# A chunked recurrence on 128 lanes of 64 steps instead of 256 lanes of 32

## The edit

Chunks have 64 steps, so there are 32 per batch and 128 lanes, in two groups of 64. A first pass, a `sweep` of its own named "warm", runs only the last 32 steps of each chunk from a zero state; then two sweeps of 64 steps follow. Before, each sweep had 32 steps and there were four of them. All tiles that hold a group's state have 64 columns in place of 128. The token order in SBUF follows the lanes: the partition holds 64 consecutive tokens of one lane, loaded with one transfer per part where there were two, and the projection behind the recurrence reads its spans from a layout without the group index.

```diff
-STEPS = 32
+STEPS = 64
 CHUNKS = L // STEPS
 LANES = B * CHUNKS
 GL = LANES // 2
-SWEEPS = 4
+WARM, SWEEPS = 32, 2
...
-            xv = k["in_x"].rearrange("(g p t) d -> p t g d", g=2, p=GL)
-            xs = X[:].rearrange("p (t g) d -> p t g d", g=2)
-            PS = STEPS // PARTS
+            xv = k["in_x"].rearrange("(p t) d -> p t d", p=LANES)
             for c in range(PARTS):
-                for g in range(2):
-                    sp.dma_start(xs[:, c * PS:(c + 1) * PS, g, :], xv[:, c * PS:(c + 1) * PS, g, :]).then_inc(x_in[c], 16)
+                sp.dma_start(X[:, c * PT:(c + 1) * PT, :], xv[:, c * PT:(c + 1) * PT, :]).then_inc(x_in[c], 16)
...
-        xv = k["in_x"].rearrange("(g p q j) d -> p g q j d", g=2, p=GL, j=4)
-        x1v = k["x1"].rearrange("(g p q j) d -> p g q j d", g=2, p=GL, j=4)
-        one = lambda v, i, u: v[:, u % 2, bass.ds(i * 2 + u // 2, 1), :, :].rearrange("p q j d -> p (q j) d")
-        states = hist.rearrange("p m (q j g l) -> p m q g j l", j=4, g=2, l=GL)
-        span = lambda q, g: states[:, :, bass.ds(q, 1), g, :, :].rearrange("p m q j l -> p m (q j) l")
+        xv = k["in_x"].rearrange("(p q j) d -> p q j d", p=LANES, j=4)
+        x1v = k["x1"].rearrange("(p q j) d -> p q j d", p=LANES, j=4)
+        one = lambda v, i, u: v[:, bass.ds(i * SLOTS + u, 1), :, :].rearrange("p q j d -> p (q j) d")
+        states = hist.rearrange("p m (q j l) -> p m q j l", j=4, l=LANES)
+        span = lambda i, u: states[:, :, bass.ds(i * 2 + u, 1), :, :].rearrange("p m q j l -> p m (q j) l")
...
-                nc.vector.tensor_copy(both[:, i, :, :].rearrange("p g (q j) -> p q g j", j=4),
-                                      s1[n][:].rearrange("p (q g j) -> p q g j", g=2, j=4)).then_inc(ordered, 1)
+                nc.vector.tensor_copy(both[:, i, :], s1[n][:]).then_inc(ordered, 1)
...
+            sweep(nc, k, "warm", 1, first=STEPS - WARM)
             sweep(nc, k, "sweep", SWEEPS)
             look_at_defect(nc, k)
```

More of the change, by code:

```diff
@@ L142, in _ @@
             for c in range(PARTS):
-                vec.wait_ge(x_in[c], 32)
+                vec.wait_ge(x_in[c], 16)
                 for t in range(c * PT, (c + 1) * PT):
@@ L456, in project_states @@
         s1 = {n: sb(f"st1_{n}", [P, TILES]) for n in ("a", "b", "c", "d", "e", "var", "root")}
-        both = sb("both", [P, 2, 2, TILES // 2])
+        both = sb("both", [P, 2, TILES])
         s1["mean"], s1["rstd"] = sb("st1_mean", [P, TILES]), sb("st1_rstd", [P, TILES])
@@ L482, in _ @@
             for u in range(SLOTS):
-                sp.dma_start(x1[:, u, :, :], xv[:, u % 2, u // 2, :, :]).then_inc(x_in[u], 16)
+                sp.dma_start(x1[:, u, :, :], xv[:, u, :, :]).then_inc(x_in[u], 16)
             with sp.Fori(0, SPANS // SLOTS - 1) as i:
@@ L495, in _ @@
                 sp.wait_ge(x1_ready, SPANS - SLOTS + u + 3)
-                sp.dma_start(x1v[:, u % 2, SPANS // 2 - 2 + u // 2, :, :], x1[:, u, :, :]).then_inc(x1_out[u], 16)
+                sp.dma_start(x1v[:, SPANS - SLOTS + u, :, :], x1[:, u, :, :]).then_inc(x1_out[u], 16)
             sp.wait_ge(ordered, 2)
-            sp.dma_start(k["stats"].rearrange("i (g p t) -> p i g t", g=2, p=GL), both[:]).then_inc(stored, 16)
+            sp.dma_start(k["stats"].rearrange("i (p t) -> p i t", p=LANES), both[:]).then_inc(stored, 16)
             sp.wait_ge(stored, 16)
```

## The program it belongs to

```python
# x: (4, 2048, 256) float32
xn = _layernorm(x)
decay_factor = sigmoid(decay); one_minus = 1 - decay_factor
z = sigmoid(einsum('bld,ed->ble', xn, Wg) + bg)
def step(h, inp):
    x_t, z_t = inp
    error = x_t - (h @ Wr.T + br)
    h_new = decay_factor * h + one_minus * (z_t * error)
    return (h_new, h_new)
_, ys = scan(step, zeros((4, 256)), (xn, z))
x = x + einsum('bld,ed->ble', layernorm_affine(ys), Wo) + bo
x = x + ffn(_layernorm(x))   # attention + top-2 of 8 experts
```

## The kernel as it stood

| | |
|---|---|
| time, median of 3 (lowest to highest) | 2886.01 us (2885.52 to 2887.48) |
| profiled execution, its own time | 2884.22 us |
| its span | 2882.4 us |
| mean granted TensorE clock | 0.977 |
| busy: PE, DVE, ACT, POOL | 94%, 40%, 81%, 11% |
| start state of the sweeps written (L300), first and last | 114.5 and 349.3 us |
| sweep matmuls (L328), records and busy | 2048, 270.5 us |
| sweep additions on GpSimd (L360) | 512, 242.5 us |
| sweep scaling on ScalarE (L336) | 528, 182.4 us |

### One profiled run, no edit

How to read it: one execution, slowest core, us unless ns; L and a number is a source line. 1 busy time by engine, 2 the same in 40 slices (tenths; PEclk the granted TensorE clock), 3 DMA queues, 4 the chain that set the end, 5 groups by cost and what they waited for, 6 DMA issues and landing times.

```text
span 2882.4 us, 49735 instructions
## 1 busy us (share of the span) xinstructions
PE 2714.7 (94%) x17696; PEld 1273.8 (44%) x17696; DVE 1166.8 (40%) x2469; ACT 2341.0 (81%) x3176; POOL 318.8 (11%) x564
## 2 busy tenths in 40 slices
PE   5888888599999999999999999999999999999999
PEld 2577776443333334533333345333333453333333
DVE  7777778652222223622222236222222362222222
ACT  2577774279999997699999976999999769999998
POOL 0377773300000001000000000000000010000000
PEclk9999998799999999999999999999999999999999
DMA  3000003680404002804040019040400181404000
GB/s 121 4 0 0 0 0 137 208 187 1 57 1 71 1 16 72 204 2 57 1 71 1 10 59 217 8 57 1 71 1 8 41 225 19 57 1 56 1 8 23
DMA packets 78293, 149.51 MB, mean 52 GB/s; under 512 B 9816, under 2 KB 39768, under 8 KB 73368
## 3 DMA queue, kind: packets, MB, share of 16 engines
q1 hardware_dynamic: 78104, 146.96, 22.7%
HBM read 95.35 MB, written 51.45 MB: 51 GB/s over the span
## 4 chain that ended last, share of the span: by engine, by line
PE 77%; DVE 3%; ACT 1%; issue 0%; DVEq 0%
PE att_pv_ps L1045 34%; PE att_s_ps L1034 24%; PE att_x_ps L1066 14%; PE pr_q_ps L766 2%; PE att_x_ps L1054 1%; PE pr_v_ps L775 1%; DVE pr_piece L875 1%; PE pr_xT_ps L747 1%; DVE pr_peaks L877 0%; ACT att_probs L1100 0%; ACT pr_piece L806 0%; DVE xt L832 0%; PE pr_xT_ps L762 0%; ACT xt L791 0%; PE att_pv_ps L1071 0%
## 5 line engine op out<-in xcount | busy, mean ns | idle before, releaser
L1100 ACT ACTIVATE att_probs<-att_s_ps 128x1024 f32<-128x1024 f32 x2048 | 1932.3, 1037 | 184.7 <-PE att_s_ps L1034 184.7
L1045 PE MATMUL att_pv_ps<-att_probs,values 128*17 128x512 f32 x8192 | 1035.9, 600 | 0.0
L1034 PE MATMUL att_s_ps<-qst,kst 50*128 50x512 f32 x4096 | 761.4, 449 | 2.0 <-ACT att_probs L1100 1.1
L1034 PEld LDWEIGHTS att_s_ps<-qst,kst 50*128 50x128 f32 x4096 | 321.7, 186 | 755.3 <-ACT att_probs L1100 637.5
L1138 DVE TENSOR_TENSOR att_biased<-att_x_ps,att_bpair 128x512 f32<-128x512 f32 x256 | 177.0, 691 | 1101.7 <-PE att_x_ps L1066 1092.3
L1066 PE MATMUL att_x_ps<-att_wp,xt 128*128 128x512 f32 x1536 | 427.1, 413 | 0.0
L1045 PEld LDWEIGHTS att_pv_ps<-att_probs,values 128*17 128x17 f32 x8192 | 162.0, 96 | 422.9 <-issue 348.8
L1066 PEld LDWEIGHTS att_x_ps<-att_wp,xt 128*128 128x128 f32 x1536 | 269.0, 188 | 140.8 <-issue 95.0
L328 PE MATMUL sweep_pred<-state,wr 128*128 128x128 f32 x2048 | 270.5, 287 | 46.5 <-DVE state L313 27.8
L328 PEld LDWEIGHTS sweep_pred<-state,wr 128*128 128x128 f32 x2048 | 246.7, 197 | 71.0 <-DVE state L313 50.9
L360 POOL TENSOR_TENSOR sweep_free<-sweep_kept,drive 128x128 f32<-128x128 f32 x512 | 242.5, 502 | 182.0 <-ACT sweep_kept L336 182.0
(11 more groups left out here) (139 smaller groups left out, 1128.3 us busy)
## 6 DMA issues: line engine op xcount, KB each, us to landing
pieces<-pr_piece SPq DMA_DIRECT2D x64, 512.0 KB, 3.9
qst<-pieces SPq DMA_DIRECT2D x72, 256.0 KB
kst<-pieces SPq DMA_DIRECT2D x72, 256.0 KB
xy<-in_x SPq DMA_DIRECT2D x16, 512.0 KB, 7.8
proj_x<-in_x SPq DMA_DIRECT2D x16, 512.0 KB, 4.6
x<-proj_x SPq DMA_DIRECT2D x16, 512.0 KB, 3.3
acc<-x SPq DMA_DIRECT2D x16, 512.0 KB, 5.6
att_wpair<-in_wexp SPq DMA_DIRECT2D x16, 512.0 KB, 24.9
```

Source lines behind the costliest of these rows:

```text
L1034: ins = nc.tensor.matmul(s_ps[:, u % BANKS, h, :], kst[rows, g % 2, pair, kt * P:(kt + 1) * P], qst[rows, g % 2, pair, it * SPAN:(it + 1) ...
L1045: ins = nc.tensor.matmul(pv_ps[32 * h:32 * h + VC, :], values[:, kt, g * GH + h, :], probs[:, (2 * key + h // 2) % SLOTS_OF_PROBS, h % 2, ...
L1100: nc.scalar.activation(probs[:, u % SLOTS_OF_PROBS, :, :], s_ps[:, u % BANKS, :, :], ACT.Exp, scale=HD ** -0.5).then_inc(a["exp_done"].sem, 1)
```

## Timing with the edit

The edit cost 8.3% of the run time.

The changed kernel takes 3125.62 us (median of 4, 3122.67 to 3128.15) against 2885.77 us before on the same chip: a ratio of 1.0831, 95% interval 1.0812 to 1.085, 8.3% slower. The forecast was 2898 us in a range of 2870 to 2922, so the time lies far outside it.

A forecast was written before the change was run, and what follows sets the result against it. One lane group's own loop was to bound each recurrence step at 1.94 us, equal to TensorE's 16 records. 160 x 1.94 + 3 x 4.4 + about 3 is 326 us against 313, plus 13: 2898 us, range 2870 to 2922.

The forecast's parts named there:

- a record of the changed steps at 0.12 us: Recurrence on TensorE: one half-width matmul record with its weight load takes 0.12 us, against 0.128 us before.
- a step at 1.94 us: Recurrence, one step of both lane groups: 0.95 + 0.29 + 0.70 = 1.94 us, in place of 2.30.
- the slow side of the range: Whole kernel slower by over 0.2%, chance 0.55; the range ended at 2922 us.
- a record does not shrink with the lanes: Recurrence on TensorE: 16 records a step remain, each with a 128-column load; 0.107 to 0.12 us of each stays.
- what ends a step at the raised clock: Recurrence: one group's own loop, eight records 0.95 us, 0.29 us to VectorE, two VectorE operations 0.70 us.
- the write of the state: Second of VectorE's two operations per group in the recurrence: about 0.29 us at 128 columns, against 0.42 at 256.
- the 13 us forecast: Recurrence after the change: 326 us against 313 before, so plus 13 us.
- The faster outcome that the prediction allowed for: Half-width matmuls hide behind faster loads; ScalarE and GpSimd set a 1.77 us step, kernel 2872 us; faster by over 0.2%: 0.25.

## Looking back

### Why the prediction was wrong

**The main cause.** After the change the recurrence's matmuls have 64 columns, and such matmuls did not bring TensorE's clock back up after a pause. The kernel enters the recurrence after a pause of over 7 us at the lower clock, 0.50 of full, as it did before the change; with 128 columns the clock was back at 1.00 by 122 us, at most 9 us after the first matmul, with 64 it stayed at 0.50 for the whole 559 us. At 0.50 a step is 3.41 us; with the clock held at 1.00 the same step is 1.93 us in the first pass and 2.05 us in the two sweeps. 32 x 1.48 + 128 x 1.36 = 221 us of the 240 us lost. Three measurements show it from three sides:

- The changed kernel with its matmuls widened to 128 columns by streaming the same state twice took 2906.06 us, 220 us less, at a clock of 1.00 in the steps.
- The kernel before with its matmuls narrowed to 64 columns, and all else kept, took 3020.66 us against 2881.65, at a clock of 0.50.
- The changed kernel with 12 wide, unused matmuls ahead of each sweep took 2935.95 us: the narrow matmuls held the raised clock as long as they ran on. With the burst only ahead of the first pass it took 3094.47 us: the first 32 steps ran at 1.00 and the other 128 at 0.50.

**The step that failed.** The prediction took the matmul records' time from steps at the raised clock (0.96 on average over the recurrence) and put a record of the changed steps at 0.12 us and a step at 1.94 us, without naming the clock as a condition. In the changed kernel a record took 0.213 us and a step 3.41 us, at a clock of 0.50. The trace before has rows that raise the question: the clock is 0.50 in the window from 114 to 118 us, ahead of the recurrence's first steps, and it falls to 0.50 again around the start of each of the other sweeps. So the clock has to be won back there, by whatever matmuls the steps have, and the change halves exactly these. A case with the clock lost was missing among the possible outcomes; the slow side of the range ended at 2922 us. What it is in a 64-column matmul that leaves the clock down was not taken apart further.

The Trainium skill says in "TensorE: Matmul & The Clock Gate", section "Part 1: The HAM clock gate", that "the default state is throttled, and activity releases the throttle." That is what the trace before shows at 118 to 126 us. After the change, though, TensorE's records cover the stretch from 122 to 126 us fully (4.00 of 4.00 us), which is more than before (3.53), and the clock stays at 0.50. Here the measurement decides: a busy PE in the rows did not mean a raised clock.

**Right: a record does not shrink with the lanes.** The prediction said that each of the 16 records of a step carries its own load of 128 weight columns and so hardly shrinks when the lanes are halved. At the lower clock a record takes 0.213 us at either width (20 or 21 records in 4 us). At the raised clock eight records and the hand-over to VectorE took 1.31 us with 128 columns before the change, and 1.25 us with 64 in the burst kernel. That it is the load that fixes this time was read from the loads' durations, and no run changed the loads: by the rows, 128 columns at 0.91 ns each are 0.116 us. The same page of the Trainium skill, section "LDWEIGHTS (loading the stationary operand)", has a load take its columns divided by 1.2 in ns; an estimate from this is 107 ns for 128 columns, and 213 ns if a record holds two loads. The lower clock's 0.213 us agrees with two; at the raised clock a record takes 0.121 us in the first pass, and the measurement decides.

**Right: what ends a step at the raised clock.** The prediction had one lane group's own loop end each step: eight records and the hand-over to VectorE, 0.95 + 0.29 = 1.24 us, then two VectorE operations up to the group's next matmul, 0.70 us. Rows of the burst kernel in a sweep (start us, duration us) show that loop:

```profile
249.82 0.59 ACT L336 ACTIVATE sweep_kept<-state,keep 128x64 f32<-128x64 f32 x2 [0.25 <-DVE state L311]
249.84 4.86 PE L328 MATMUL sweep_pred<-state,wr 128*128 128x64 f32 x37
...
251.09 0.29 DVE L304 TENSOR_TENSOR sweep_bent<-sweep_pred,gain 128x128 f32<-128x128 f32 x1 [0.28 <-PE sweep_pred L328]
...
251.41 0.42 DVE L311 TENSOR_TENSOR state<-sweep_free,sweep_bent 128x128 f32<-128x128 f32 x1
```

A group's matmuls start at 249.84 us, together with ScalarE, which waited for the same state. Their products are multiplied by the gain (L304) 1.25 us later, at 251.09; the L304 between them, at 250.06, is the other group's. From there to the group's next matmul it is 2.05 - 1.25 = 0.80 us. TensorE's records cover this time without a gap, but its weight loads do not, 47.26 us of 50, so TensorE does wait for the state. At the lower clock both cover it fully, and there TensorE ends each half step: two VectorE operations of 0.29 us in place of 0.42 bought nothing.

**Off in size: the write of the state.** The prediction put both VectorE operations at 0.29 us. The multiplication took 0.29 us in every run of the changed kernel; the write of the state took 0.29 us at the lower clock and in the first pass, but 0.42 us in the sweeps of the burst kernel at the raised clock (0.37 with 128-column matmuls). What lengthens it there was not tried. So the step is 1.93 us in the first pass, where the forecast was 1.94, and 2.05 us in the sweeps, 128 x 0.11 = 14 us more than reckoned. With 128-column matmuls, and so with the clock back, the change cost 24 us against the 13 us forecast. So even without the loss of the clock the change would have lost: 32 steps of 1.93 us and 128 of 2.05 us are 324 us against 128 steps of 2.30 us, 294 us. In the burst kernel 54 us over before remain, of which the bursts are at least 31 us (72 records, 0.43 us each at the raised clock), leaving at most 23. The faster outcome that the prediction allowed for, a step of about 1.77 us set by ScalarE and GpSimd, came in no run.

**Fell on the way.** The first theory, that narrow matmuls themselves let the clock go, predicted the first two measurements and failed at the burst, where it would have given about 3160 us in place of the 2935.95 measured. The next, that the clock is lost only in the long pauses between blocks of the program, failed too: without a burst between the two sweeps the kernel took 3010.4 us in place of about 2925, as the clock fell at that turnover, just after a wait of 2.88 us.

### What to carry to other kernels

A duration read from a row of TensorE holds for the clock it was measured at. When a change narrows matmuls, look in the trace for the pauses ahead of and between them and for what raises the clock there now; here the kernel before lost the clock around the pause ahead of each of its four sweeps and won it back within 7 us with matmuls of 128 columns, and with 64 columns a clock once lost stayed lost to the end of the recurrence. Cutting a recurrence into fewer, longer chunks also buys little where a matmul's time does not shrink with the lanes: half the lanes cost the same 16 records a step, and 25% more steps cost 25% more records.

### What the hardware showed that was not expected

- Raising and holding the clock are different things. Matmuls of 64 columns did not raise it in 547 us of busy time, at full cover of the engine but for two waits of about 3 us, and held it at 1.00 for a whole sweep of 131 us once 12 wide matmuls had raised it.
- Halving the columns of a float32 matmul gained next to nothing at either clock. In the sweeps at the raised clock 50 us held 392 records of 64 columns and 392 of 128 alike (0.128 us each on average, waits for the state included), and at the lower clock a record took 0.213 us at both widths.
- A wait of 2.88 us between the two sweeps was followed by the loss of the clock in one kernel, with 64-column matmuls and the burst ahead of the sweeps alone. In another, with 128-column matmuls, a wait of the same length left it at 1.00 (windows below, the second of them with the first matmuls after the wait), while a wait of 3.1 us ahead of its first sweep lost it for a few us (0.64 from 184 to 188 us). What decides between these was not tried.

```profile
316.00:318.00 2.00, 0.00 (x0) 0.00 (x0) 0.66 (x6) 0.77 (x3) 0.00 (x0) 1.00 0.00 0
318.00:320.00 2.00, 1.78 (x16) 1.78 (x16) 0.73 (x4) 1.07 (x4) 1.15 (x4) 1.00 0.00 0
```
